# Attention output projection with two buffers per PSUM tile, transposes issued one tile later

**Profile.** The page is one execution under the profiler, slowest core; times in us unless marked ns, Lnnn a source line. Parts: engine busy times, 40 slices in busy tenths (PEclk is TensorE's granted clock), DMA queues, the critical chain, the costliest instruction groups (busy, mean ns, idle before and its releaser), DMA issues.

```text
span 3609.7 us, 34481 instructions; the slowest of 8 cores (3572.9 to 3609.7 us)
## 1 busy us (share of the span) xinstructions
PE 2594.4 (72%) x10044; PEld 948.5 (26%) x10044; DVE 1535.0 (43%) x2354; ACT 579.8 (16%) x958; POOL 516.7 (14%) x933
## 2 busy tenths in 40 slices
PE   3646985666888864489989756588887449998960
PEld 2212332221222221133434322122222103443420
DVE  3874564565434443321321346544443433132126
ACT  0100111111222311211011011132222021101101
POOL 3000001000000003042343100000000305234310
PEclk9767998775555557699999977655555859999985
DMA  5012002000000004385485110000000348548422
GB/s 79 0 30 41 13 17 55 4 1 0 1 1 1 1 12 60 57 110 78 60 120 73 18 35 1 1 1 1 1 1 12 41 69 121 73 62 119 71 54 93
DMA packets 136867, 143.09 MB, mean 40 GB/s; under 512 B 33436, under 2 KB 115356, under 8 KB 136688
## 3 DMA queue, kind: packets, MB, share of 16 engines
q0 software_dynamic: 129632, 128.01, 24.7%
q1 hardware_dynamic: 7056, 12.88, 1.0%
HBM read 249.90 MB, written 12.58 MB: 73 GB/s over the span
## 4 chain that ended last, share of the span: by engine, by line
PE 52%; DVE 22%; issue 8%; DMA 7%; ACT 5%; POOL 3%; DVEq 1%; ACTq 0%; SPq 0%; POOLq 0%
PE pA L1088 6%; PE pG L1093 6%; PE pP L292 5%; PE pX3a L1144 5%; PE pX3b L1144 4%; PE pAV L724 4%; DMA W1g<-w_i 3%; DVE g2f L313 3%; DVE scr L679 3%; PE pST L774 2%; PE pST L771 2%; PE pWo L841 2%; PE pS L666 1%; DVE XT L165 1%; PE pS L774 1%
## 5 line engine op out<-in xcount | busy, mean ns | idle before, releaser
L1088 PE MATMUL pA<-HN,W1a 128*128 128x512 bf16 (+1 forms) x1408 | 352.9, 396 | 83.6 <-DMA W1g<-w_i 52.9
L1112 DVE SCALAR_TENSOR_TENSOR HG<-pA,b1ac,scr 128x512 bf16<-128x512 f32 (+1 forms) x176 | 132.1, 750 | 564.7 <-ACT scr L1107 564.7
L1093 PE MATMUL pG<-HN,W1g 128*128 128x512 bf16 (+1 forms) x1408 | 341.0, 386 | 0.0
L1070 POOL DMA_DIRECT2D W1a<-w_i x352 | 214.8, 610 | 710.3 <-PE pG L1093 705.8
L1107 ACT ACTIVATE scr<-pG,b1gc 128x512 bf16<-128x512 f32 (+1 forms) x176 | 120.9, 687 | 838.9 <-PE pG L1093 838.9
L527 PE MATMUL pQKV<-AQ,XT 128*128 128x512 bf16 x768 | 228.7, 469 | 8.6 <-DVE rope L501 8.6
L1074 POOL DMA_DIRECT2D W1g<-w_i x352 | 218.0, 619 | 18.8 <-issue 18.8
L794 DVE TENSOR_TENSOR APT<-APT,m 128x128 bf16<-128x128 bf16 x256 | 57.7, 226 | 371.5 <-ACT APT L790 371.5
L1088 PEld LDWEIGHTS pA<-HN,W1a 128*128 128x128 bf16 (+1 forms) x1408 | 139.2, 101 | 268.2 <-issue 118.9
L824 POOL DMA_DIRECT2D AO<-wo_i x8 | 4.3, 561 | 1395.4 <-DVE AoT L757 1395.4
L292 PE MATMUL pP<-WqkvT,XT 128*128 128x512 bf16 x768 | 188.9, 390 | 0.0
(11 more groups left out here) (223 smaller groups left out, 3343.0 us busy)
## 6 DMA issues: line engine op xcount, KB each, us to landing
W1a<-w_i POOLq DMA_DIRECT2D x320, 128.0 KB, 6.6
W1g<-w_i POOLq DMA_DIRECT2D x320, 128.0 KB, 6.8
W2i<-w_i POOLq DMA_DIRECT2D x42, 256.0 KB, 26.7
wst<-Wqkv POOLq DMA_DIRECT2D x24, 256.0 KB, 3.9
AQ<-wqkv_i POOLq DMA_DIRECT2D x16, 384.0 KB, 13.8
XS<-x POOLq DMA_DIRECT2D x16, 256.0 KB, 16.4
x1h<-XS SPq DMA_DIRECT2D x16, 256.0 KB, 2.0
out<-of_sb SPq DMA_DIRECT2D x8, 512.0 KB, 3.2
```

Source lines behind the costliest of these rows:

```text
L1070: E("ge", lambda e, j=j, b5=b5, wa=wa, l=l, bb=bb: e.dma_start(out=W1a[bb][:, 512 * j:512 * j + wa], in_=self.dw1[l, 128 * j:128 * (j + 1) ...
L1088: ins = e.matmul(pA[pp][0:wh, :], W1a[bb][:, 512 * j + 128 * i5:512 * j + 128 * i5 + wh], HNc[:, 512 * j:512 * (j + 1)], start=(j == 0), s ...
L1093: ins = e.matmul(pG[pp][0:wh, :], W1g[bb][:, 512 * j + 128 * i5:512 * j + 128 * i5 + wh], HNc[:, 512 * j:512 * (j + 1)], start=(j == 0), s ...
L1112: E("ve", lambda e, wh=wh, pc=pcglob, pp=pp: e.scalar_tensor_tensor(HG[0:wh, 512 * pc:512 * (pc + 1)], pA[pp][0:wh, :], b1ac[0:wh, pc:pc + ...
```

**Starting point.**

| what | before |
|---|---|
| time, median of 2 runs (lowest to highest) | 3629.82 us (3604.24 to 3655.41) |
| time of the profiled execution | 3611.27 us |
| its span, slowest core (all cores) | 3609.7 us (3572.9 to 3609.7) |
| TensorE busy | 2594.4 us (72%) |
| VectorE busy | 1535.0 us (43%) |
| ScalarE busy | 579.8 us (16%) |
| mean granted TensorE clock, by core | 0.745 to 0.749 of full speed |
| projection matmuls, line 841, first and last start | 1331.6 and 2851.5 us |

**Computes.**

```python
def _layer(x, wqkv, qs, ksc, wo, lg, lb, w1, b1, w2, b2):
    h = shift_token(x)                       # second half of the features: previous token
    q, k, v = jnp.split(h @ wqkv, 3, axis=-1)
    q, k, v = to_heads(q), to_heads(k), to_heads(v)
    q, k = rotary_xpos(l2norm(q) * qs, l2norm(k) * ksc)
    o = local_attention(q, k, v)             # windows of 512, one window back
    x = x + o @ wo                           # <- here: o is 2048x512, wo 512x1024
    h = layernorm(shift_token(x)) * lg + lb
    a, g = jnp.split(h @ w1 + b1, 2, axis=-1)
    return x + (a * gelu(g)) @ w2 + b2
```

**Change tried.** The stage gets two pWo and two pT4b, used by tiles in turn. A projection now waits for the residual add of the tile two before it. The transpose of tile t is issued after the projection and the residual add of tile t + 1, and waits for the copy of tile t - 2. The last transpose stands behind the loop. The matmuls, adds and copies are the same in number, shape and data.

```diff
--- before.py
+++ after.py
@@ -817,8 +817,8 @@
         st3 = ExitStack()
         stP3 = ExitStack()
         AO = self.sb(st3, "AO" + L, [128, 4 * 1024])
-        pWo = self.ps(stP3, "pWo" + L, [128, 1024])
-        pT4b = self.ps(stP3, "pT4b" + L, [128, 1024])
+        pWo = [self.ps(stP3, f"pWo{i}" + L, [128, 1024]) for i in range(2)]
+        pT4b = [self.ps(stP3, f"pT4b{i}" + L, [128, 1024]) for i in range(2)]
         do = f"do{l}"
         for gch in range(4):
             E("ge", lambda e, gch=gch, l=l: e.dma_start(
@@ -829,29 +829,37 @@
         do_done = (do, C[do])
         ve_x2 = {}
         ve_xt2 = {}
+
+        def emit_tr2(tt):
+            w = [("ve", ve_x2[tt])]
+            if tt >= 2:
+                w.append(("ve", ve_xt2[tt - 2]))
+            ve_xt2[tt] = self.transpose_tile_to_xt(tt, pT4b[tt % 2], w)
+
         for t in range(NT):
             w = [do_done, ("ve", ve_attn_done), ("dh", self.x1h_stored)]
-            if t > 0:
-                w.append(("ve", ve_x2[t - 1]))
-
-            def mwo(e, t=t):
+            if t > 1:
+                w.append(("ve", ve_x2[t - 2]))
+
+            def mwo(e, t=t, pw=pWo[t % 2]):
                 ins = None
                 for c in range(2):
                     for gch in range(4):
-                        ins = e.matmul(pWo[:, 512 * c:512 * (c + 1)],
+                        ins = e.matmul(pw[:, 512 * c:512 * (c + 1)],
                                        AoT[:, 2048 * gch + 128 * t:2048 * gch + 128 * (t + 1)],
                                        AO[:, 1024 * gch + 512 * c:1024 * gch + 512 * (c + 1)],
                                        start=(gch == 0), stop=(gch == 3))
                 return ins
             E("pe", mwo, wait=w, inc=[("pe", 1)])
             pe_wo = C["pe"]
-            E("ve", lambda e, t=t: e.tensor_tensor(
-                self.XS[:, 1024 * t:1024 * (t + 1)], pWo[:],
+            E("ve", lambda e, t=t, pw=pWo[t % 2]: e.tensor_tensor(
+                self.XS[:, 1024 * t:1024 * (t + 1)], pw[:],
                 self.XS[:, 1024 * t:1024 * (t + 1)], op=OP.add),
               wait=[("pe", pe_wo)])
             ve_x2[t] = C["ve"]
-            ve_xt2[t] = self.transpose_tile_to_xt(
-                t, pT4b, [("ve", ve_x2[t])] + ([("ve", ve_xt2[t - 1])] if t > 0 else []))
+            if t > 0:
+                emit_tr2(t - 1)
+        emit_tr2(NT - 1)
         self.xt_ready = C["ve"]
         if self.phase == f"L{l}a":
             self.dev_out_xs([("ve", self.xt_ready)])
```

**Estimate beforehand.** A ring of add, transposes and projection, not one engine, bounds the stage at 3.99 us a tile; VectorE's 2.8 us saves 19 us a stage, 39 in both: 3630 - 39 = 3591 us, likeliest 3586, range 3550 to 3618 us.

**Effect.** New time over old: 0.9907, so faster.

Timed again beside the kernel before, the changed kernel takes 3576.94 us (median of 14 runs, 3553.69 to 3746.88) against 3612.32 us (median of 13 runs, 3597.63 to 3771.83). The ratio is 0.9907, with a 95% interval of 0.9877 to 0.9936. In microseconds that is 33.6 less (3612.32 x 0.0093), with an interval of 23 to 44.

What follows compares the result with a forecast made beforehand.

Steps and rivals of the forecast that it cites:

- a ring of add, transposes and projection: In the projection stage, occurring twice: add (1.23 us), transposes, next projection (1.89 us) each wait for the last, 3.99 us a round.
- The new bound: In the changed stage VectorE becomes the bound, with an add and a copy per tile, 2.8 us a tile.
- an idle time of 0.17 us: On VectorE in the stage: a gap between add and copy, each about 1.23 us, giving 2.8 us a tile.
- TensorE's own 2.33 us a tile: TensorE's work per tile in the changed stage: about 0.44 us for transposes and 1.89 us for the projection.
- The sum: Both stages: 1.2 us a tile, 18 us over 15 intervals, first-interval extra and longer tail; 19 us a stage, 39 in both.
- That all of it should reach the end: After the stage: nothing else runs in it and feed-forward loads wait for its end, so all 39 us reach the end.
- The feared clock: At stage start: TensorE stays at the low clock, 4.5 us a tile, stage 72 us, time about 3635 us; slower by over 2%: 0.02.
- The absolute time: Whole kernel: 3630 - 39 = 3591 us, likeliest put at 3586 us because the profiled run of before was faster than its median.

Runs made afterwards that it cites:

- the four experiments: Runs beside the kernel before: new order alone 0.9974, changed kernel with one pT4b 0.9874, second buffers alone 0.9979, changed kernel with copy on ScalarE 0.9895.

**Why the prediction was right.**

- **What bounded the stage.** The prediction said that neither engine was the bound, but a ring of add, transposes and projection at 3.99 us a tile. That held. With the second buffers in place and the old order of issue, the round stayed at 3.99 us and the time at 0.9979 of before (0.9928 to 1.0029). With the new order and single buffers it fell to 3.43 us, and with both to 2.66 us.
- **The main cause of the measured gain.** The projection of the next tile no longer waits for the add of this one. Two steps were needed for it: issuing the transposes behind the next projection on TensorE's in-order list, and a second PSUM tile for the projection. The stage fell from 68.9 to 47.3 us in the first layer and from 68.9 to 47.2 in the second, 43.3 us together. Neither part does it alone: the order alone left the stages at 61.3 and 62.0 us, the buffers alone at 67.5 and 68.5. The second tile for the transposes hardly matters: with one, the stages were 48.5 and 48.0 us.
- **The new bound.** VectorE was named, with an add and a copy at 2.8 us a tile. The engine is right: with the copy moved to ScalarE the stages fell to 39.8 and 40.0 us. The size was 0.14 us a tile too large. The prediction put an idle time of 0.17 us, seen once before an add behind a copy, between all operations. Back to back they start 1.33 us apart for a duration of 1.23, so a tile costs 2.66 us. TensorE's own 2.33 us a tile was too large as well, but without effect: with the copy on ScalarE, where TensorE is the bound, a round takes 2.17 us. The Trainium skill (VectorE: DVE Perf Modes, The TRN2 errata) gives (N + 151)/0.96 ns for a float32 add, checked there at 512 and 2048 elements. For 1024 that makes an estimate of 1224 ns. The trace agrees, with 1224 to 1225 ns for an add that reads float32 from PSUM and writes bf16.
- **The sum.** The prediction took 1.2 us off each of 15 rounds, a little over 1 us more off the first of them, which runs in part at the low clock, and added 0.5 us at the end. It stated 19 us a stage and 39 in both; its terms add up to about 18.6 and 37. Measured in the profiled executions were 21.7 a stage and 43.3 in both. On the slowest core in the first layer (69.4 to 47.2 us), rounds 2 to 15 gave 18.8 us, 1.34 each. The first gave 3.8 (5.87 to 2.02 us between the first two adds), where some 2.3 were predicted. The clock rose 4 us into the stage there and no longer 9. The end took back 0.4 us (3.49 to 3.88 from the last add to the last copy's end). The two terms that were too small, the round and the first round, make up the difference. The timed gain was 33.6 us, with an interval of 23 to 44, which holds both numbers.
- **That all of it should reach the end.** This fits the runs, though they can't show it to a few us. The loads of the next stage wait for the last copy, so the program behind should only shift. The part between the stages took 1371.8 us after 1375.9, and the part behind them 748.5 after 745.6 (medians of the cores). In the four experiments these parts took 1374.0 to 1380.2 and 746.5 to 748.7 us, so a loss of some us would not be seen. The median core of an execution took 3548.8 us with the change (14 executions) and 3588.0 without (10, on the chip of the experiments), 39.2 less.
- **The feared clock.** The time would have been slower if the denser pattern had left TensorE at the low level of 1.2 GHz. It did not. On the slowest core the clock rose 4 us into the stage, while two projections ran back to back, and some 9 us into it before. So the denser pattern had the high clock sooner here, in most stages.
- **The absolute time.** The forecast was 3586 us from a median of 3630 that rested on two runs. With 13 runs the kernel before stood at 3612.32 us, 17.5 lower. That 3576.94 us came within 9 us of the forecast is in part luck: the starting value was 17.5 us too high, and the 44 us taken off it (3630 - 3586) were too many against 35.4 between the two medians. The ratio is the better thing to judge: 39 of 3630 us less is 0.989, and 0.9907 was measured.

**What to carry to other kernels.**

When two engines idle in turn in every round, sum one round along its waits and compare it with each engine's own work. If the ring is longer, look both at what buffer the next producer waits for and at what stands before it in its engine's list. A second buffer behind an instruction that waits for the consumer gives nothing (the time stayed at 0.9979 of before), and a new order with one buffer gives only what it takes out of the ring (3.43 us a round from 3.99, where both together gave 2.66). The Trainium skill (Perfetto Trace Analysis, Optimization Strategy) says that a gap repeating on the engine that should be saturated can mean too little SBUF or PSUM for the next tile. Here that was one of two conditions, since TensorE still waited 1.65 us for the add in every round with the buffers alone, as it had before.

**What the runs showed of the hardware that was not expected.**

Behind the second projection stage, some cores ran for some 150 us or more at a granted clock of 0.81, which is neither of the two levels and no mixture of them. Every window of 10 us between 3010 and 3080 us on core 1 shows 0.81 as well. Windows of the changed kernel, first core 1 and then core 2 of the same die. The columns are the length, the busy times of PE, PEld, DVE, ACT and POOL, then the granted clock, the DMA share and GB/s.

```profile
2949.30:2999.30 50.00, 50.00 (x192) 20.70 (x191) 9.01 (x12) 8.24 (x12) 21.70 (x42) 0.81 0.73 91
2999.30:3049.30 50.00, 47.84 (x170) 17.68 (x169) 17.98 (x29) 1.37 (x2) 13.96 (x27) 0.79 0.50 80
3010.00:3089.00 79.00, 79.00 (x293) 30.47 (x291) 20.24 (x29) 4.22 (x7) 12.06 (x23) 0.81 0.30 45
```

```profile
2970.00:3020.00 50.00, 46.35 (x202) 19.53 (x200) 20.57 (x34) 5.49 (x8) 26.25 (x50) 0.97 0.86 120
3020.00:3070.00 50.00, 50.00 (x226) 21.45 (x225) 9.40 (x10) 4.81 (x7) 8.46 (x16) 1.00 0.20 24
```

The 0.79 is 0.81 with a short piece at 0.50 in it. Cores 0 and 1 ran so, and their part behind the second stage took 764.0 and 769.3 us, against a median of 748.5. In the profiled execution with the copy to XT moved to ScalarE it was cores 2 and 3, at 780.7 and 788.9 us. The profiled execution of the kernel before has no such stretch. The Trainium skill (TensorE: Matmul & The Clock Gate, Part 1: The HAM clock gate) describes a third state at 13/16 of the clock, 81.2%, as a limit on peak current that takes a whole die. The level agrees with the 0.81 here. That it takes the whole die does not, since core 2 stood at 0.97 to 1.00 in the same part of the program. Such a stretch makes a core's part behind the stage 15 to 42 us longer than the median here, but it is not the only reason why the slowest core's time scatters. The slowest core lay some 24 us above the median core, before and after the change alike, and 19.1 us above it in the profiled execution of the kernel before, without such a stretch. Whether a shorter stage makes such stretches more frequent was not tested.
